# An eleventh table on chip for two macros, and a new order of products, layers and rows

### What is the reference?

```python
e = jnp.stack([tbl_0[ids[:, 0]], tbl_1[ids[:, 1]], ..., tbl_26[ids[:, 26]]], axis=1)   # 2048 x 27 x 128
dot = jnp.einsum('bnd,bmd->bnm', e, e)
z = dot.reshape(2048, 27 * 27)[:, idx]            # the 351 pairs i < j
h = jnp.concatenate([z, dense_ctx], axis=1)       # 2048 x 367
h = jnp.maximum(h @ W_top1 + b_top1, 0.0)         # 512
h = jnp.maximum(h @ W_top2 + b_top2, 0.0)         # 256
y = h @ W_top3                                    # 1
```

### What does the change do?

The list of steps is written anew. A macro is now the units of all tables with the rows of the first tile, then the first tile's products, the layers of the macro before and the rows of the second tile in turns, then the second tile's products. For macros 3 and 6 the last of the gathered tables (1250 rows) is picked by a unit of ten chunks instead of the batch (0, 4), so these macros have 32 gathers. The first products of a tile wait only for the rows of that tile and those before it. The weights and the eleventh table have room of their own before the macros start: the weights, which were loaded three at once and then one for each low half that was done, are all asked for at once, and the first ids of the second macro are asked for ahead of the first product store.

```diff
+ON_CHIP = ON_PE + [ON_POOL[-1]]
+MIXED = (3, 6)
...
     EARLY = 5
     PRO = ["U", "R", "U", "R", "U", "R", "U", "U", "R", "R", "U", "R", "U", "U", "R", "U", "R", "U", "R"]
-    BODY = [("H", 0), ("D", 0, 0, 0), ("H", 1), "E", ("C",), ("D", 0, 0, 1), ("H", 2), "E", ("D", 0, 1, 0), ("H", 3), "E", ("D", 0, 1, 1),
-            ("D", 1, 0, 0), ("G", 0), "E", ("D", 1, 0, 1), ("G", 1), "E", ("D", 1, 1, 0), ("S",), ("D", 1, 1, 1),
-            "U", "R", "U", "R", "U", "R", "U", "R", "U", "R", "U", "U", "R", ("Z",), "U", "R", "U", "R", "U", "R"]
+    FIRST_D = [("D", 0, 0, 0), "E", ("D", 0, 0, 1), "E", ("D", 0, 1, 0), "E", ("D", 0, 1, 1), ("D", 1, 0, 0), "E", ("D", 1, 0, 1), "E",
+               ("D", 1, 1, 0), ("D", 1, 1, 1)]
+    UNITS_ROWS = ["U", "R", "U", "R", "U", "R", "U", "R", "U", "R", "U", "U", ("Z",), "U", "U", "U"]
+
+    PRODUCTS = [("D", 0, 0, 0), ("H", 0), ("D", 0, 0, 1), ("C",), ("R", 1, 0), ("H", 1), ("D", 0, 1, 0), ("H", 2), ("R", 1, 1), ("D", 0, 1, 1),
+                ("H", 3), ("R", 1, 2), ("G", 0), ("R", 1, 3), ("D", 1, 0, 0), ("G", 1), ("D", 1, 0, 1), ("S",), ("D", 1, 1, 0), ("D", 1, 1, 1)]
+
+    PRODUCTS_LAST = [("D", 0, 0, 0), ("H", 0), ("D", 0, 0, 1), ("R", 1, 0), ("H", 1), ("D", 0, 1, 0), ("H", 2), ("R", 1, 1), ("D", 0, 1, 1),
+                     ("H", 3), ("R", 1, 2), ("G", 0), ("G", 1), ("S",), ("R", 1, 3),
+                     ("D", 1, 0, 0), ("D", 1, 0, 1), ("D", 1, 1, 0), ("D", 1, 1, 1)]
 
     def steps_of(order, m):
...
             elif x == "R":
-                steps.append(("R", m + 1) + RB[r])
+                steps.append(("U", m + 1, NO) if RB[r] == (0, 4) and m + 1 in MIXED else ("R", m + 1) + RB[r])
                 r += 1
...
     STEPS = steps_of(PRO, -1)
-    for mm in range(NM + 1):
-        STEPS += steps_of([x for x in BODY if mm < NM or x[0] in "HGS"], mm)
-    at = STEPS.index(("Z", NM - 1))
-    STEPS[at:at + 1] = [("T", n) for n in range((NF + 3) // 4)] + [("P", c) for c in range(len(ZC))]
-    STEPS = [x for x in STEPS if x not in (("C", 0), ("C", NM - 1))]
+    STEPS += steps_of(FIRST_D, 0)
+    for mm in range(NM - 1):
+        STEPS += steps_of(UNITS_ROWS, mm) + steps_of(PRODUCTS if mm < NM - 2 else PRODUCTS_LAST, mm + 1)
+    STEPS += [("T", n) for n in range((NF + 3) // 4)] + [("P", c) for c in range(len(ZC))]
+    STEPS += steps_of([x for x in PRODUCTS if x[0] in "HGS"], NM)
 
     USE = {x: n for n, x in enumerate(x for x in STEPS if x[0] in "UR")}
 
     UNITS = [x[1:] for x in STEPS if x[0] == "U"]
     UNIT = {x: n for n, x in enumerate(UNITS)}
+
+    ROWS = [x[1:] for x in STEPS if x[0] == "R"]
...
+        with nc.sbuf_tensor("before_split", [P, 2 * NZ * MACRO], fp32) as held:
+            raw_last = held[0:RP, 0:RAW]
         z_hi = sb("z_hi", [P, NZ, MACRO], f32r)
         z_lo = sb("z_lo", [P, NZ, MACRO], f32r)
+
+        with nc.sbuf_tensor("before_layers", [P, H1C * 2 * MACRO], fp32) as held:
+            raw_weights = [held[:, 2 * H2 * n:2 * H2 * (n + 1)] for n in range(H1C * MACRO // H2)]
...
-        parts = [work[:, H2_AT:H2_AT + 2 * H2], stage[:, 0, :], stage[:, 1, :]]
+        parts = [work[:, H2_AT:H2_AT + 2 * H2]] + raw_weights
...
             def load_weights(n):
-
-                if n < 3:
+                if n == 0:
+
                     sp.wait_ge(lo_done, NO)
-                else:
-                    sp.wait_ge(w_lo_done, n - 2)
...
-            for n in range(3):
+                sp.dma_start(out.rearrange("(m r) o -> m o r", m=NM)[m], y).then_inc(y_sent, 16)
+
+            for n in range(NW):
                 load_weights(n)
+            load_table(NO)
+
+            ids_upto(UNIT[1, EARLY - 1] + NIDS)
             for m in range(NM - 1):
                 products(m)
                 pairs(m)
                 if m > 0:
                     send(m - 1)
                 for n in range(EARLY if m == 0 else 0, NO):
-                    if m == 0 and 3 <= n - EARLY + 2 < NW:
-                        load_weights(n - EARLY + 2)
 
                     ids_upto(UNIT[m + 1, n] + NIDS)
...
-                for i, (t, b) in enumerate(RB):
-
-                    wait(pool, rows_full, NB * (m - 1) + i + 1 if m else 0)
+                for t, b in (x[1:] for x in ROWS if x[0] == m):
+
+                    wait(pool, rows_full, max([n + 1 for n, x in enumerate(ROWS) if x[0] < m and x[1:] == (t, b)], default=0))
...
-                if m == 0:
+                if m == 0 or n == NO:
 
                     pe.wait_ge(hi_done, n + 1)
...
-                pe.wait_ge(gathered[t, b], 16 * len(batch(t, b)) * (m + 1))
+                pe.wait_ge(gathered[t, b], 16 * len(batch(t, b)) * len([x for x in ROWS if x[0] <= m and x[1:] == (t, b)]))
...
-                    pe.wait_ge(turned_out, max(USE[("U", m, NO - 1)], USE[("R", m, t, 4 if t == 0 else 3)]) + 1)
+                    pe.wait_ge(turned_out, max(n for x, n in USE.items() if x[0] == "U" and x[1] == m or x[0:2] == ("R", m) and x[2] <= t) + 1)
...
+                if m == 0:
+
+                    act.wait_ge(lo_done, NTAB)
                 nc.scalar.copy(z_hi[:, :, :], zt)
...
+                if step == ("R", 1, 0, 1):
+                    table_high(NO)
...
+                if step == ("R", 1, 0, 1):
+                    table_low(NO)
```

More of the change, by code:

```diff
@@ L47, in dlrm_tower @@
     NO = len(ON_PE)
+    NTAB = len(ON_CHIP)
     RB = [(0, 0), (0, 1), (0, 2), (0, 3), (0, 4), (1, 0), (1, 1), (1, 2), (1, 3)]
-    NB = len(RB)
     RP = 125
-    KTS = [tables[f].shape[0] // RP for f in ON_PE]
-    CHUNK0 = [sum(KTS[:n]) for n in range(NO + 1)]
-    NCH = CHUNK0[NO]
+    KTS = [tables[f].shape[0] // RP for f in ON_CHIP]
+    CHUNK0 = [sum(KTS[:n]) for n in range(NTAB + 1)]
+    NCH = CHUNK0[NTAB]
     RING = 24
@@ L155, in dlrm_tower @@
         w2_lo = sb("w2_lo", [P, H1C, H2], f32r)
-        y = sb("y", [1, MACRO], fp32)
-        stage = sb("stage", [P, 2, 2 * H2], fp32)
         w3 = sb("w3", [P, H2C], fp32)
@@ L162, in dlrm_tower @@
         raw = [ap[0:RP, :] for ap in [work[:, n * RAW:(n + 1) * RAW] for n in range(3)] + raw_more]
+        RAWS = [raw[n % NRAW] for n in range(NO)] + [raw_last]
         dots = work[:, 0:NF * G].rearrange("p (b g) -> p b g", b=NF)
@@ L167, in dlrm_tower @@
         z = emb[0:G, 0, :, :].rearrange("p n d -> p (n d)")[:, 0:S * KZ].rearrange("p (s k) -> p s k", s=S)
+        y = work[0:1, H2_AT + H2C * MACRO:H2_AT + (H2C + 1) * MACRO]
         h2 = work[:, H2_AT:H2_AT + H2C * MACRO].rearrange("p (c n) -> p c n", c=H2C)
@@ L171, in dlrm_tower @@
         gram = [nc.dram_tensor(f"gram{n}", [P, BB * G], fp32).ap() for n in range(2)]
-        parts = [work[:, H2_AT:H2_AT + 2 * H2], stage[:, 0, :], stage[:, 1, :]]
+        parts = [work[:, H2_AT:H2_AT + 2 * H2]] + raw_weights
         W_PARTS = [(parts[c][0:w, 0:H1], w1_hi[0:w, c, :], w1_lo[0:w, c, :], w_top1[c * P:c * P + w, :]) for c, (_, w) in enumerate(ZC)]
-        W_PARTS += [(parts[c // 2], w2_hi[:, c:c + 2, :].rearrange("p c h -> p (c h)"), w2_lo[:, c:c + 2, :].rearrange("p c h -> p (c h)"),
+        W_PARTS += [(parts[NZ + c // 2], w2_hi[:, c:c + 2, :].rearrange("p c h -> p (c h)"), w2_lo[:, c:c + 2, :].rearrange("p c h -> p (c h)"),
                      w_top2[c * P:(c + 2) * P, :].rearrange("(c p) h -> p c h", p=P)) for c in range(0, H1C, 2)]
@@ L291, in load_idsb @@
                 sp.dma_start(idsb[0:RP, u % NIDS, :],
-                             ids_t[ON_PE[n]:ON_PE[n] + 1, MACRO * m:MACRO * (m + 1)].to_broadcast([RP, MACRO])
+                             ids_t[ON_CHIP[n]:ON_CHIP[n] + 1, MACRO * m:MACRO * (m + 1)].to_broadcast([RP, MACRO])
                              ).then_inc(idsb_in[u % NIDS], 16)
             def load_table(n):
-                wait(sp, lo_done, n - NRAW + 1)
+                if n < NO:
+                    wait(sp, lo_done, n - NRAW + 1)
                 if n >= 3:
                     sp.wait_ge(raw_in[(n - 3) % NRAW], 32 * ((n - 3) // NRAW + 1))
-                src = tables[ON_PE[n]].rearrange("(p k) d -> p (k d)", k=KTS[n])
+                src = tables[ON_CHIP[n]].rearrange("(p k) d -> p (k d)", k=KTS[n])
                 for p0, p1 in ((0, RP // 16 * 16), (RP // 16 * 16, RP)):
-                    sp.dma_start(raw[n % NRAW][p0:p1, 0:KTS[n] * D], src[p0:p1, :]).then_inc(raw_in[n % NRAW], 16)
+                    sp.dma_start(RAWS[n][p0:p1, 0:KTS[n] * D], src[p0:p1, :]).then_inc(raw_in[n % NRAW], 16)
             def ids_upto(u, sent=[0]):
@@ L353, in send @@
                 sp.wait_ge(h_out, (H2C + 1) * (m + 1))
-                sp.dma_start(out.rearrange("(m r) o -> m o r", m=NM)[m], y[:, :]).then_inc(y_sent, 16)
-            for n in range(3):
+                sp.dma_start(out.rearrange("(m r) o -> m o r", m=NM)[m], y).then_inc(y_sent, 16)
+            for n in range(NW):
                 load_weights(n)
+            load_table(NO)
+            ids_upto(UNIT[1, EARLY - 1] + NIDS)
             for m in range(NM - 1):
@@ L529, in table_high @@
```

(10 more changed lines are left out.)

### What did one profiled run look like?

One profiled execution on the slowest core, in us unless ns is written; L12 is line 12 of the kernel. 1 busy time (PEld: TensorE's weight loads), 2 busy tenths in 40 slices (PEclk: granted clock), 3 DMA queues, 4 the chain that ended last, 5 costly groups with the idle time before them and its releaser, 6 DMA issues.

```text
span 391.2 us, 14346 instructions
## 1 busy us (share of the span) xinstructions
PE 335.7 (86%) x6231; PEld 312.3 (80%) x6231; DVE 254.7 (65%) x758; ACT 186.0 (48%) x269; POOL 267.6 (68%) x279
## 2 busy tenths in 40 slices
PE   0777598875299999899999999999999999999976
PEld 0666597765287998799888998899889987999875
DVE  4478899705641949566783969396929593875241
ACT  2245662463313664256534663377337642665252
POOL 5777778777777777777777777777777777770000
PEclk9878699995879999999999999999999999999999
DMA  6978683367522657354643665266526662540000
GB/s 157 209 203 227 149 154 103 96 185 142 125 68 57 203 100 129 86 186 101 118 111 104 182 111 125 69 211 117 125 59 214 114 130 64 198 109 14 6 2 0
DMA packets 35559, 47.58 MB, mean 122 GB/s; under 512 B 16959, under 2 KB 27735, under 8 KB 35497
## 3 DMA queue, kind: packets, MB, share of 16 engines
q1 hardware_dynamic: 26249, 28.83, 25.0%
q0 software_dynamic: 8704, 17.84, 24.0%
q10 hardware_dynamic: 544, 0.00, 0.1%
HBM read 37.46 MB, written 9.18 MB: 119 GB/s over the span
## 4 chain that ended last, share of the span: by engine, by line
PE 47%; DMA 21%; DVE 19%; SPq 7%; issue 4%; ACT 2%; DVEq 0%
DVE onehot L645 16%; PE dot_ps L437 11%; PE turned L410 9%; PE turned L412 8%; PE h_ps L466 6%; DMA work<-in_tbl_dram 6%; DMA idsb<-in_ids_t_dram 5%; SPq L276 4%; PE h_ps L467 4%; DMA gram<-work 4%; PE h_ps L468 4%; DMA before_weights<-in_tbl_dram 4%; DMA work<-in_W_top_dram 3%; PE turned L422 2%; PE h_ps L509 2%
## 5 line engine op out<-in xcount | busy, mean ns | idle before, releaser
L391 POOL DMA_INDIRECT emb<-in_tbl_dram,ids_sb x272 | 266.9, 981 | 84.3 <-issue 80.8
L645 DVE TENSOR_SCALAR onehot<-idsb,rowid 125x256 fp32r<-125x256 int32 x656 | 202.9, 383 | 60.6 <-DMA idsb<-in_ids_t_dram 39.1
L410 PE MATMUL turned<-onehot,tab_hi 125*128 125x256 f32 x656 | 177.7, 306 | 26.8 <-DVE tab_lo L623 15.4
L412 PE MATMUL turned<-onehot,tab_lo 125*128 125x256 f32 x656 | 169.5, 292 | 0.0
L410 PEld LDWEIGHTS turned<-onehot,tab_hi 125*128 125x128 f32 x656 | 131.3, 200 | 31.6 <-issue 19.4
L412 PEld LDWEIGHTS turned<-onehot,tab_lo 125*128 125x128 f32 x656 | 131.7, 201 | 0.0
L552 ACT COPY emb_t<-turned 128x512 f32<-128x512 f32 x64 | 81.3, 1281 | 0.0
L544 ACT COPY emb_t<-turned 128x256 f32<-128x256 f32 x75 | 51.6, 688 | 58.8 <-PE turned L412 58.8
L437 PE MATMUL dot_ps<-emb_t 128*27 128x27 f32 x4096 | 57.4, 193 | 5.4 <-issue 4.3
L437 PEld LDWEIGHTS dot_ps<-emb_t 128*27 128x27 f32 x4096 | 47.4, 105 | 17.3 <-issue 6.5
L422 PE MATMUL turned<-ident,emb 128*128 128x128 f32 x272 | 42.2, 278 | 6.3 <-DMA emb<-in_tbl_dram,ids_sb 3.2
(11 more groups left out here) (51 smaller groups left out, 195.5 us busy)
## 6 DMA issues: line engine op xcount, KB each, us to landing
idsb<-in_ids_t_dram SPq DMA_DIRECT2D x80, 125.0 KB
gram<-work SPq DMA_DIRECT2D x7, 864.0 KB
emb<-in_tbl_dram,ids_sb POOLq DMA_INDIRECT x272
gram<-work SPq DMA_DIRECT2D x7, 416.0 KB
work<-in_tbl_dram SPq DMA_DIRECT2D x6, 448.0 KB
work<-gram SPq DMA_DIRECT2D x77, 27.0 KB
before_weights<-in_tbl_dram SPq DMA_DIRECT2D x3, 448.0 KB
before_weights<-in_tbl_dram SPq DMA_DIRECT2D x1, 560.0 KB
```

The source lines that it names most:

```text
L391: nc.gpsimd.indirect_dma_start(out=emb[:, tile, n, :], out_offset=None, in_=tables[f], in_offset=bass.IndirectOffsetOnAxis(ap=ids_sb[:, T ...
L410: nc.tensor.matmul(bank[:, 0:MACRO], tab_hi[0:RP, CHUNK0[n] + k, :], onehot[0:RP, c % RING, :], start=(k == 0), stop=False)
L412: nc.tensor.matmul(bank[:, 0:MACRO], tab_lo[0:RP, CHUNK0[n] + k, :], onehot[0:RP, c % RING, :], start=False, stop=(k == KTS[n] - 1)).then_ ...
L645: nc.vector.tensor_scalar(onehot[0:RP, c % RING, :], idsb[0:RP, u % NIDS, :], rowid[KTS[n]][0:RP, k:k + 1], None, ALU.is_equal).then_inc(o ...
```

### What were the times without the change?

| | |
|---|---|
| median of 3 runs | 394.18 us (391.65 to 395.62) |
| the profiled execution: time, span | 393.05 us, 391.2 us |
| TensorE busy | 335.7 us, 86% |
| VectorE busy | 254.7 us, 65% |
| GpSimd busy | 267.6 us, 68% |
| ScalarE busy | 186.0 us, 48% |
| mean granted TensorE clock | 0.956 |

### What did the forecast say?

Two bounds: GpSimd's gathers, 347.5 + 2.5 + 5 + 18 = 373 us, and TensorE, 391.2 + 4.5 - 16 = 380 us of span, the later. Likeliest 380 us, range 373 to 389.

### Faster or slower?

Change in run time: +6.5%.

The changed kernel takes 420.22 us in the median of four executions (417.54 to 424.14), the kernel before 394.9 us, a fourth execution of it counted in. The ratio is 1.0648, 95% interval 1.0535 to 1.0761: 6.5% slower, where 380 us were forecast. Wherever a ratio is given, disturbed executions are left out; for the kernel without the eleventh table that left too few for a ratio, and its profiled execution is used.

What follows compares the result with a forecast made beforehand.

Steps and rivals of the forecast that it cites:

- 16 us of TensorE's idle time: Taken off TensorE's span: about 12 us idle between 80 and 110 us, 2 us from the clock there, 2 us of later waits.
- TensorE's bound: TensorE's own work, the later of two bounds: 391.2 + 4.5 - 16 = 380 us of span.
- a span of 373 us: GpSimd's bound: gathers end at 347.5, then 2.5 landing and transposes, 5 second tile's products, 18 the end.
- 2 to 3 us more than its span: Executions were said to run 2 to 3 us over the span; shrinking tail waits kept the forecast at 380 us.
- The term for the extra chunks: On TensorE, 20 more chunks of one-hot columns at 0.24 us, 4.8 us, less four short transposes; 4.5 in the sum.
- 12 of the 15 us: TensorE's idle time in 80 to 110 us expected back, from products not needing second-tile rows and weights asked for at once.
- 2 more for the clock: 2 us expected back on TensorE from the granted clock in 80 to 110 us.
- the way to slower: VectorE's one-hot columns and late ids hold TensorE 2 to 3 us a macro, early gap stays: 399 us; slower 0.05.
- The end: The turned products and last layers, from 373.5 us to the span's end at 391.2 before, put at 18 us.

### Why was the prediction wrong?

The forecast was 380 us, faster; the kernel takes 420.22 us against 394.9, 6.5% slower. The main cause is the new order of the steps: with the old order put back and all else of the change kept, the kernel took 399.07 us, 1.4% above before. The new order loses on TensorE's path in two separate ways that the runs show. ScalarE's copies are laid bare ahead of the products (14.1 us of waits), and the broadcast ids of a macro's last units come late behind a product store (12.5 us of span). With both repaired and all else of the change kept the kernel took 395.6 us, 1.0004 of the kernel before (0.9957 to 1.005). The forecast failed in two steps: it counted 16 us of TensorE's idle time as won, and it had no term for what the new order costs TensorE anywhere else.

Some words used below: a macro is 256 samples; a unit is one on-chip table, whose rows TensorE picks with one-hot columns, one column for a chunk of 125 rows; a row batch is a group of gathered rows that TensorE turns; the tail is all behind the last unit.

**Where the 28.0 us of span lie.** This is an estimate from one profiled execution of each kernel, by stretches of the timeline. A row batch costs TensorE 0.44 us: units with a batch between them start 2.36 us apart, and eight chunks of 0.24 us are 1.92. In the old order eight batches stand between the first and the last unit of a macro, in the new one five; so three batches of each macro, 1.3 us, have only moved from the unit stretches into the gaps behind them (7.9 us in six stretches).

| us of span | against before |
|---|---|
| up to the units of macro 2 | -3.1 |
| ScalarE's copies, 2.0 us in each of five gaps and in the tail | 12.0 |
| unit stretches of macros 2 to 7, beyond moved batches and chunks | 5.4 |
| the extra chunks, 2.2 us in each of two macros | 4.4 |
| the rest of the gaps | 2.2 |
| the rest of the tail | 7.1 |

**That TensorE's bound ends last: right.** The forecast had the gathers end at 347.5 us, which gave a span of 373 us, and put TensorE's own work at 380 us. GpSimd's last gather started at 355.4 us (at 346.3 us in the kernel with both repairs), and TensorE turned its rows 34 us later. So taking four gathers away could bring nothing here, and moving layers ahead of the last gather did not shorten the tail. From the last unit matmul to the end it took 44.6 us, before 34.2 us. The forecast also let an execution take 2 to 3 us more than its span; it takes 1.8 to 1.9 us more in every run.

**The term for the extra chunks: right.** 20 chunks at 0.24 us, less four transposes, was put at 4.5 us. With the old order and the rest of the change kept, the kernel took 399.07 us, 1.4% (some 5 us) above the kernel before. With the ids asked for early, a unit stretch takes 24.1 us with the eleventh table and 21.9 us without: 2.2 us each, 4.4 us for both.

**The 16 us to be won back: the step that failed first.** The forecast took 12 of the 15 us that TensorE idles between 80 and 110 us as won once the products no longer waited for the second tile's rows. TensorE's busy time there did rise from 14.97 to 22.86 us. Yet the units of macro 2 began at 123.3 us in place of 126.4: 3.1 us, where 12 and 2 more for the clock had been counted. The first products came 14.5 us earlier (96.2 against 110.7 us), but behind them stood the same work, at a granted clock of 0.83 between 80 and 110 us, 4.1 us of waiting for the low half of the weights, and four row batches that had stood ahead of them before. Idle time in a stretch is not won unless the work behind it moves up too.

**The missing term: what an order costs at its seams.** A seam is where a step now stands directly behind the one it needs. The sum had no line for it. In the old list every group of products had a layer step or a row batch between itself and the unit it needs; ScalarE's copy, 0.7 us for a unit and 1.2 us for a batch, ran under it. In the new list the first tile's products stand directly behind the last unit, and the second tile's directly behind the last batch. TensorE waited 0.76 and 1.25 us there in each of seven macros. With a layer step put into each of the two seams, and nothing else changed, these waits vanished and the kernel took 409.72 us, 1.0409 of before. The five gaps between the unit stretches took 84.4 us before. With three more row batches in each they would take 91.0 us; measured are 103.2 us, and 94.6 with the copies covered. Of the 12.2 us above 91.0 the two waits are 10.0.

**The late ids: named as the way to slower, and not counted.** The forecast gave them 2 to 3 us a macro and 399 us, and held it unlikely. With three row batches gone, a unit stretch should be 3 x 0.44 = 1.3 us shorter. But the ids of the last two units were still asked for behind the product store, the load of the dense features and the twelve loads that bring the pairs back. They landed 17.7 us after the last product of the macro (141.03 against 123.36). TensorE reached these units sooner, found no columns, and then went at VectorE's 0.30 us a column. With the ids asked for ahead of the store, and nothing else changed, the six stretches fell from 148.1 to 137.3 us, and the kernel took 408.92 us, 1.0398 of before. That is 1.8 us a macro, a little under the forecast's 2 to 3; its chance was too low. Not all of it came with the change. Without late ids and with its three batches more, a stretch of the kernel before would take 21.9 + 1.3 = 23.2 us; it takes 24.4. So some 7 of the 10.8 us seem to be in the kernel before as well, and 5.4 us are what the change added to its stretches. This is an estimate: the kernel before was not run with its ids asked for early. The Trainium skill says in "DMA: Bandwidth & Descriptors", section "Rules for kernel authors", to issue a DMA early, compute, and wait late; the traces agree, with 24.7 us of VectorE's waiting for ids against 3.8.

**That the two are separate.** Covering the copies alone gained 10.5 us by the medians, the early ids alone 11.3 us, both together 24.6 us; by the spans it is 14.6, 12.5 and 24.3 us. Were they one loss seen twice, the second repair would have brought nothing. That they add exactly is not shown, since executions of one kernel lie several us apart. The reason is argued: both are on one engine's in-order path. A bare copy delays TensorE in the gap, and the late ids are asked for only from the end of the products on, so a delay of the products delays them too.

**The end: mis-sized, and in part open.** The forecast put the time from the first transpose of the last products to the end at 18 us, as before. It took 21.6 us, the kernel before 17.7 us, with the same 103 matmuls at a mean granted clock of 0.79 against 1.00. Just ahead of it TensorE waited 2.41 us in the middle of the last products, for nothing that the profile shows, and 1.05 us more behind them. Here the clock falls to 0.50, the lower of its two levels (1.2 GHz):

```profile
395.00:397.60 2.60, 0.41 (x17) 0.31 (x17) 0.06 (x1) 0.88 (x1) 0.00 (x0) 0.69 0.00 0
397.60:400.00 2.40, 2.40 (x12) 2.01 (x13) 0.60 (x4) 0.47 (x4) 0.00 (x0) 0.50 0.03 7
```

All five profiled kernels with the new order have such a wait of 2.0 to 2.6 us in their last products, and their end takes 19.1 to 21.6 us. The three with the old order have none above 1.1 us, and their end takes 17.7 us at a clock of 1.00. So this loss comes with the order too, and neither repair removes it: with both the end took 20.6 us and the whole tail 41.0 us, against 34.2 before. The kernel with both repairs makes up for it, by the estimate above, with the late ids that the kernel before still has. In the new order the last products stand together with no layer step between them, 256 small matmuls in a row. Length alone does not explain such a wait: with the old order put back, one of 3.55 us stands near 62 us beside a run of 64. That the grouping brings the wait, and that the idle time lets the clock fall, is argued, not tested. Nor is it settled why the kernel without the eleventh table was 3.5 us ahead before its first unit of it would have run.

### What carries over to other kernels?

When you move steps in a list that several in-order engines walk, go through every new pair of neighbours. Ask which engine's copy lies between them and what now covers it; here a seam of one microsecond cost its full size in every macro, on an engine that had been busy for 49.13 of 50 us. Do the same for the transfers that were just in time: here the unit stretches were rid of row batches worth 7.9 us and gave 5.4 us of it back, until their ids were asked for earlier. And price an idle stretch by how much earlier the next fixed point can come, not by the idle time in it.

### What did the runs show of the hardware?

Some gathers took much longer on GpSimd than the usual 0.94 us. The longest of the changed kernel lies beside a run of columns on VectorE (timelines of both engines):

```profile
62.13 6.03 POOL L409 DMA_INDIRECT emb<-in_tbl_dram,ids_sb  x1 [0.30 <-issue]
...
61.68 6.35 DVE L668 TENSOR_SCALAR onehot<-idsb,rowid 125x256 fp32r<-125x256 int32 x24
```

It ended at 68.16 us, 0.13 us after the 24 columns. The change is not what brings it: the kernel before with one layer step moved has such a gather too, 6.04 us long and ending 0.12 us after 24 columns. The changed kernel and the one without the eleventh table have one of 4.87 and 4.88 us that ends 0.12 us after eight columns, a split of weights and eight columns more. The kernel before itself had the same 24 columns from 62.74 us and no long gather beside them, so a run of columns is not enough for it. The Trainium skill, "SBUF — State Buffer", section "A bandwidth-pool intuition that's wrong (but worth ruling out)", says that a DMA from GpSimd beside a VectorE copy waits for descriptors that GpSimd can't write until VectorE lets go of the port that they share, about 115 ns past VectorE's end. The ends of these four gathers fit that, and no run here isolates it.
